# VectorE's share of a memory unit in another order, with mask and maximum of the attention in one instruction

**Profiler page.** One profiled execution on the slowest core, in us unless ns is written; L12 is line 12 of the kernel. 1 busy time (PEld: TensorE's weight loads), 2 busy tenths in 40 slices (PEclk: granted clock), 3 DMA queues, 4 the chain that ended last, 5 costly groups with the idle time before them and its releaser, 6 DMA issues. The chain is left out here.

```text
span 4237.6 us, 58175 instructions
## 1 busy us (share of the span) xinstructions
PE 3598.5 (85%) x17882; PEld 2210.5 (52%) x17882; DVE 3240.3 (76%) x10431; ACT 2207.6 (52%) x4733; POOL 1418.1 (33%) x1565
## 2 busy tenths in 40 slices
PE   3688979797979898599898798899799888798896
PEld 2455555555555555355555455555455555455554
DVE  5475756666666766588988789888788898789886
ACT  3334343434343342366666566666566666666664
POOL 0000000000000000266555455556456556465654
PEclk9888879797979899699999899999899999999998
DMA  4000000000000000111111111111011111111112
GB/s 121 7 1 8 1 7 1 7 1 7 1 8 1 8 1 7 38 55 32 33 51 32 30 52 32 34 55 34 25 55 34 53 33 34 50 34 32 54 32 39
DMA packets 56666, 120.35 MB, mean 28 GB/s; under 512 B 27520, under 2 KB 35968, under 8 KB 53888
## 3 DMA queue, kind: packets, MB, share of 16 engines
q0 software_dynamic: 33280, 68.22, 6.4%
q1 hardware_dynamic: 22896, 46.15, 3.6%
q10 hardware_dynamic: 144, 1.82, 0.1%
HBM read 115.06 MB, written 1.05 MB: 27 GB/s over the span
## 5 line engine op out<-in xcount | busy, mean ns | idle before, releaser
L1652 PE MATMUL ps<-wts,table 128*128 128x384 f32 x4096 | 1542.7, 501 | 0.0
L1726 ACT ACTIVATE exps<-ps,shift 128x768 f32<-128x768 f32 x1024 | 920.7, 900 | 816.6 <-PE ps L1638 751.0
L1770 DVE SCALAR_TENSOR_TENSOR wts<-ps,exps 128x768 f32<-128x768 f32 x1024 | 979.0, 956 | 278.3 <-ACT exps L1726 67.1
L1881 POOL DMA_INDIRECT gathered<-table_rows_dram,rows x1040 | 991.8, 954 | 333.7 <-issue 319.8
L1652 PEld LDWEIGHTS ps<-wts,table 128*128 128x128 f32 x4096 | 775.3, 196 | 358.2 <-issue 32.1
L1638 PE MATMUL ps<-mixes,sel 128*128 128x384 f16 x2048 | 522.1, 338 | 223.9 <-DVE wts L1770 148.4
L2423 POOL IOTA order<- 128x54 int32 x1 | 0.2, 168 | 1727.4 <-PEq L2407 1727.4
L1906 POOL TENSOR_TENSOR gathered<-gathered 128x1024 f32<-128x1024 f32 (+2 forms) x192 | 278.7, 1452 | 686.2 <-DVE row_weights L1869 676.2
L1090 PE MATMUL ps<-path,tree_w 128*128 128x512 f16 x2040 | 485.6, 389 | 1.6 <-ACT path L1216 1.1
L1638 PEld LDWEIGHTS ps<-mixes,sel 128*128 128x128 f16 x2048 | 169.9, 102 | 494.9 <-DVE wts L1770 294.1
L1892 ACT ACTIVATE gathered<-gathered,row_weights 128x128 f32<-128x128 f32 x1024 | 362.5, 394 | 69.6 <-DMA gathered<-table_rows_dram,rows 68.0
(11 more groups left out here) (301 smaller groups left out, 5622.4 us busy)
## 6 DMA issues: line engine op xcount, KB each, us to landing
table<-table_dram SPq DMA_DIRECT2D x9, 2048.0 KB
gathered<-table_rows_dram,rows POOLq DMA_INDIRECT x1040, 2.5
front<-head_dram SPq DMA_DIRECT2D x66, 128.0 KB, 2.1
path<-tree_w_dram SPq DMA_DIRECT2D x16, 512.0 KB, 8.6
room<-win_dram SPq DMA_DIRECT2D x9, 640.0 KB, 3.8
path<-wide_dram SPq DMA_DIRECT2D x1, 1920.0 KB, 12.3
packed<-pack_dram ACTq DMA_DIRECT2D x1, 1774.0 KB, 12.5
wo<-head_dram SPq DMA_DIRECT2D x64, 16.0 KB
```

The costliest lines, as they stand in the source:

```text
L1652: pe.matmul(m.ps[:, 4 + u % 2, 0:NDENSE], m.table[:, table, c * 128:(c + 1) * 128], m.wts[:, (u * CHUNKS + c) % RING, :], start=c == 0, st ...
L1726: a.activation(m.exps[:, at, :], m.ps[:, at, 0:NDENSE], ACT.Exp, bias=m.shift[:, 0:1]).then_inc(s["exp"], 1)
L1770: v.scalar_tensor_tensor(m.wts[:, at, :], m.ps[:, sums, 0:NDENSE], 0.0, m.exps[:, sums, :], ALU.is_ge, ALU.mult).then_inc(s["weights"], 1)
L1881: pool.indirect_dma_start(m.gathered[:, place, r, :], None, m.dram["table_rows"], bass.IndirectOffsetOnAxis(m.rows[:, r:r + 1], 0)).then_i ...
```

**Old kernel.**

| | before |
|---|---|
| median of 3 runs | 4241.4 us (4241.04 to 4243.45) |
| profiled execution | 4239.36 us, span 4237.6 us |
| mean granted TensorE clock | 0.907 of full speed |
| PE busy | 3598.5 us (85%) |
| PE weight load busy | 2210.5 us (52%) |
| DVE busy | 3240.3 us (76%) |
| ACT busy | 2207.6 us (52%) |
| POOL busy | 1418.1 us (33%) |

**Computes.**

```python
def _pk(x, Wq_pk, pk_keys):
    ...
    scores, idx = jax.lax.top_k(sim, PK_TOPK)              # 16 best of 64 keys, for both halves
    index = idx0[..., :, None] + idx1[..., None, :]         # 256 pairs
    score = scores[0][..., :, None] + scores[1][..., None, :]
    final_scores, pk_idx = jax.lax.top_k(score, FINAL_TOPK) # 16 best pairs
    return softmax(final_scores), take_along_axis(index, pk_idx, axis=-1)
...
k = jnp.einsum('bnhk,bnhkd->bnhd', kv_scores, keys_table[ind])
v = jnp.einsum('bnhk,bnhkd->bnhd', kv_scores, values_table[ind])
sim = jnp.where(causal, jnp.einsum('bihd,bjhd->bhij', q, k), neg)
attn = jax.nn.softmax(sim, axis=-1)
out = jnp.einsum('bhij,bjhd->bhid', attn, v)
```

**Modification.** In VectorE's program of a unit, `dve_key_numbers` moves from steps 12 and 15 to step 0 of the next unit, `dve_kv` from step 2 to 1, `dve_row_numbers` from 1 to 2, `dve_less_largest` from 5 to 6, the 8-largest searches from 9 and 10 to 12, and their strikes from 11 and 12 to 14 and 15. `dve_chosen_rows` is in three parts, now at steps 9, 10 and 11 (before: the compare at 6, product and sum at 8), and `dve_row_weights` moves from step 8 to 11. The mask's addition and the maximum, two instructions over 512 elements at steps 5 and 6, become four `tensor_tensor_reduce` over 128 elements at step 5. ScalarE's scaling of the gathered rows moves one step later, to steps 1 to 8. TensorE's turn of the row sum moves from step 14 to step 1 of the next unit.

```diff
             self.link(v, v.tensor_copy(m.places32[:], m.places[:]))
             self.link(v, v.tensor_tensor(m.chosen[:], spread(m.order[:], 1, TOPK), spread(m.places32[:], 2, CANDIDATES),
                                          ALU.is_equal))
+        elif part == 1:
+            self.link(v, v.tensor_tensor(m.chosen[:], m.chosen[:], spread(m.row_numbers[:], 1, TOPK), ALU.mult))
         else:
-            self.link(v, v.tensor_tensor(m.chosen[:], m.chosen[:], spread(m.row_numbers[:], 1, TOPK), ALU.mult))
             if m.backs:
 
                 v.wait_ge(s["rows_scaled"], TOPK * k)
...
         v.tensor_tensor(m.kvT[:], m.ps[:, 4 + q, :], m.factorT[:, q, :], ALU.mult).then_inc(s["kv"], 1)
 
     def dve_masked(self, v, k):
+
         m, s = self.m, self.s
         v.wait_ge(s["kv_turned"], k)
-        v.tensor_tensor(m.msk[:].rearrange("p (b t) -> p b t", b=GS), m.ps[:, 7, :].rearrange("p (b t) -> p b t", b=GS),
-                        spread(m.w["causal"], 1, GS), ALU.add).then_inc(s["masked"], 1)
-
-    def dve_attention_max(self, v, k):
-        m, s = self.m, self.s
-        v.wait_ge(s["masked"], k)
-        self.link(v, v.tensor_reduce(m.amax[:], m.msk[:].rearrange("p (b t) -> p b t", b=GS), AX.X, ALU.max))
+        for b in range(GS):
+            at = slice(b * T, (b + 1) * T)
+            last = v.tensor_tensor_reduce(m.msk[:, at], m.ps[:, 7, at], m.w["causal"], 1.0, LOWEST, ALU.add, ALU.max,
+                                          m.amax[:, b:b + 1])
+        self.link(v, last)
         v.tensor_scalar(m.amax[:], m.amax[:], -F ** -0.5, None, ALU.mult).then_inc(s["attn_max"], 1)
 
     def dve_out(self, v, k, group):
...
                 lay.dve_best16(v, part)
             for second in range(2):
                 lay.dve_places(v, second)
-            for part in range(2):
+            for part in range(3):
                 lay.dve_chosen_rows(v, 1, part)
             lay.dve_floor(v, 1)
             lay.dve_less_largest(v, 0)
...
                 for p in range(PAIRS):
                     for c in (2 * p, 2 * p + 1):
                         lay.pe_sum(pe, u, c)
+                    if u and p == 1:
+                        lay.pe_turn_row_sum(pe, u - 1)
                     for c in (2 * p - LAG, 2 * p + 1 - LAG):
                         if c >= 0:
                             lay.pe_product(pe, u, c)
...
                         lay.pe_out(pe, k)
                     if p == 14:
                         lay.pe_spread_factor(pe, k)
-                    if p == 14:
-                        lay.pe_turn_row_sum(pe, u)
+            lay.pe_turn_row_sum(pe, UNITS - 1)
             for c in range(CHUNKS - LAG, CHUNKS):
                 lay.pe_product(pe, UNITS - 1, c)
 
...
                 k, other = u + 1, (u + 1) % 2
                 for p in range(PAIRS):
                     lay.act_exp(a, u, p)
-                    if p < TOPK // 2:
-                        lay.act_scale_rows(a, u, 2 * p)
+                    if 0 < p <= TOPK // 2:
+                        lay.act_scale_rows(a, u, 2 * p - 2)
                     if p == 4:
                         lay.act_values(a, k)
                     if p == 5:
...
                 for p in range(PAIRS):
                     lay.dve_weights(v, u, p)
                     if p == 0:
+                        if u:
+                            for second in range(2):
+                                lay.dve_key_numbers(v, other, second)
                         lay.dve_candidates(v)
                     if p == 1:
+                        lay.dve_kv(v, k, other)
                         lay.dve_best16(v, 0)
+                    if p == 2:
                         lay.dve_row_numbers(v, (u + 1) % GROUPS == 0)
-                    if p == 2:
-                        lay.dve_kv(v, k, other)
                     if p == 3:
                         lay.dve_best16(v, 1)
                         lay.dve_places(v, 0)
...
                         lay.dve_places(v, 1)
                     if p == 5:
                         lay.dve_masked(v, k)
+                    if p == 6:
                         lay.dve_less_largest(v, other)
-                    if p == 6:
-                        lay.dve_attention_max(v, k)
                         lay.dve_less_threshold(v, other)
-                        lay.dve_chosen_rows(v, k, 0)
                     if p == 7:
                         lay.dve_split(v, k, other)
                     if p == 8:
-                        lay.dve_chosen_rows(v, k, 1)
                         lay.dve_mixes(v)
                         lay.dve_factor(v, k)
+                    if p == 9:
+                        lay.dve_chosen_rows(v, k, 0)
+                    if p == 10:
+                        lay.dve_chosen_rows(v, k, 1)
+                    if p == 11:
+                        lay.dve_chosen_rows(v, k, 2)
                         lay.dve_row_weights(v, k)
-                    if p in (9, 10):
-                        lay.dve_first8(v, k, u % 2, p - 9)
                     if p == 12:
-                        lay.dve_key_numbers(v, u % 2, 0)
-                    if p in (11, 12):
-                        lay.dve_strike8(v, u % 2, p - 11)
+                        lay.dve_first8(v, k, u % 2, 0)
+                        lay.dve_first8(v, k, u % 2, 1)
                     if p == 13:
                         lay.dve_out(v, k, (j * UNITS + (u + groups - 1)) % groups)
                     if p in (14, 15):
+                        lay.dve_strike8(v, u % 2, p - 14)
                         lay.dve_second8(v, p - 14)
-                    if p == 15:
-                        lay.dve_key_numbers(v, u % 2, 1)
+            for second in range(2):
+                lay.dve_key_numbers(v, (UNITS - 1) % 2, second)
 
 
 def last_back(nc, m, lay):
...
         def _(v):
             lay.dve_kv(v, 1, 1)
             lay.dve_masked(v, 1)
-            lay.dve_attention_max(v, 1)
             lay.dve_out(v, 1, lay.groups - 1)
 
 
```

**Predicted.** The prediction took a loop through GpSimd's gathers, ScalarE and VectorE to bound the unit: 0.5 us more over 60 units, 30 us, plus 12 us at pass ends, about +42 us, giving 4283 us, range 4205 to 4315.

**Effect.** New time over old: 1.0197, so slower.

| | before | after |
|---|---|---|
| median | 4242.42 us of 4 runs (4241.04 to 4256.54) | 4327.45 us of 4 runs (4320.73 to 4340.75) |
| profiled execution | 4239.36 us, span 4237.6 us | 4320.73 us, span 4318.9 us |
| DVE busy over the span | 3240.3 us | 3242.7 us |

The ratio of the runs is 1.0197, 95% interval 1.0164 to 1.0229. The direction was right and the size was not: +85 us by the medians against the forecast +42 us, and 4327 us lies above the range's 4315 us. The interval holds 1.02: the kernel is slower beyond doubt, but whether by more than 2% the runs leave open. The granted TensorE clock is no cause of the loss, since it was 0.922 in the profiled execution after and 0.907 before.

A forecast was written before the change was run, and what follows sets the result against it.

The forecast's parts named there:

- a loop over two units that had slack: Row weights, GpSimd's gathers, ScalarE's scaling and exponential, VectorE back to row weights: some 35.3 us before, 37.7 us after.
- the new order without the loop: VectorE's flattened steps alone: unit falls to about 36.2 us, total 4184 us; faster was given 0.22.
- the unit before: Length of a unit before the change, from one start of GpSimd's sum to the next: 37.35 us.
- the time until the last row is there: From GpSimd's start: last gather issued at 26.2 us, landed at 28.7 us, then scaled by ScalarE in about 0.3 us.
- the rest of the loop: From the last row's scaling through exponential and VectorE's weights, compare, product, sum to GpSimd's release: 8.7 us.
- The ends of the passes: Gathers must land before the barrier and are released some 3 us later: 4 times 3 is 12 us.
- a unit becomes 37.7 to 38 us, 0.5 us more: The loop sets the unit's length after the change; over 60 units this costs 30 us.
- The fused mask: VectorE's mask addition and maximum fused: saves perhaps 0.5 us of VectorE's work per unit.

**Why the prediction was right in kind and wrong in size.**

**The main cause, as forecast: the change closes a loop over two units that had slack.** The row weights of the sparse sequence release GpSimd; it adds up rows and issues 16 gathers, the last of which lands 29.0 us after GpSimd's start (26.5 + 2.5) in a unit followed through the trace. ScalarE, in order, scales that row in front of the exponential of step 9; VectorE needs this exponential before its steps 9, 10 and 11, at the end of which the new row weights now stand. In that unit of the changed kernel this adds up to 38.07 us, and the units measured 38.29 us on average against 36.97 us before. ScalarE's wait for the gathered rows went from 68 to 434 us. With VectorE's new order kept and only ScalarE's scaling moved from steps 1 to 8 to steps 3 to 10, the kernel took 4096 us in place of 4327 us; with it at steps 0 to 7 it took 4415 us. With compare, product, sum, row weights and scaling put back in their old places it took 4241 us, as before. The kernel before with only these and the scaling moved took 4404 us, since its two searches still stood inside the loop.

The traces show the same in every unit. From the end of the last row's scaling to GpSimd's next start the changed kernel took 8.6 us in 59 of the 60 intervals inside the passes (8.7 us in the other), whatever the unit's length. In the kernel before, this stretch ran from 6.1 to 8.2 us, so there it was no fixed chain. Even in a unit of 35.70 us of the kernel before, the exponential of step 8, behind the last scaling, had ended 0.65 us before VectorE began that step's weights, so the loop did not set the unit.

**That the new order without the loop would shorten a unit was right, and underrated.** The forecast let VectorE alone bring a unit to about 36.2 us, with its work put at 34 us. With the loop loosened by the later scaling the unit took 34.40 us, and in one such unit VectorE was busy 32.95 of 34.39 us. It waited 136.7 us in front of its weights in the whole execution, and 71.5 us of that are the three waits (23.9, 24.0 and 23.6 us) at the starts of the second, third and fourth pass. The two together, new order and later scaling, are worth 2.6 us per unit, or 146 us (4242.7 to 4096.35); their shares were not separated.

**The first mis-sized term was the unit before.** The forecast took 37.35 us from the one unit whose rows it had read. The mean of the 56 units inside the passes is 36.97 us: units of 35.7 and 36.0 us are among them. That is 0.38 us of the missing 0.82 us per unit.

**The second was the time until the last row is there.** The forecast put the landing at 28.7 us after GpSimd's start and the scaling at 0.3 us, 29.0 us in all, and 8.7 us for the rest of the loop, together 37.7 us. Measured over the 60 intervals inside the passes, the last scaling ended after 29.67 us on average (28.98 to 32.06 us), and the rest took 8.6 us. So the rest was right, and the whole shortfall lies in GpSimd's sum and gathers, which the forecast took as constant from one unit. In 30 of the 60 units one of the 16 issues took 1.24 to 1.33 us in place of 0.94 us; in the kernel before none inside these intervals took over 1.14 us. In the four longest units, one in each pass (40.1 to 40.7 us), the last issue began 27.7 to 28.0 us after the start in place of 26.0 to 26.9 us; in one of them, read row by row, the second issue waited 1.83 us in place of 0.30 us. In seven more (38.7 to 39.7 us) the last gather was issued at its usual time, but its scaling ended 3.9 to 4.5 us after that in place of about 3.0 us. Why single issues and landings are late stays open. In the kernel before, the same stretch varied too (last scaling done after 29.0 to 30.7 us), and the five units in which it was longest (over 30.5 us) took 36.6 to 37.4 us, no more than most. A loop without slack passes on every delay of its members, and the forecast counted on none.

**The ends of the passes were nearly right.** Forecast were 12 us over four passes, since the row weights come some 3 us later in a unit. From the last start of GpSimd's sum in a pass to the first one in the next, the three ends grew by 8.0 us together, 2.7 us each.

**So the step that failed** is "a unit becomes 37.7 to 38 us, 0.5 us more": the units measured 38.29 us and 1.32 us more, 74 us over the 56 units. Counted as the forecast did, from one start of GpSimd's sum to the next, the 60 intervals inside the passes took 79.5 us more in place of 30 us. The range's upper end, 4315 us, allowed for 0.5 us more per unit than forecast and the error was 0.8 us.

**The fused mask saved a little less than said, and changed nothing in the time.** Four fused instructions and their accumulator reads took 0.96 us up to the scaling of the maximum; the two separate ones had taken 0.60 and 0.71 us. So about 0.35 us of a unit was freed where perhaps 0.5 us was forecast. VectorE's busy time over the span did not fall with it (3242.7 us against 3240.3 us); with compare, product, sum and row weights back in their old places and the fused mask kept it was 3234.6 us. The fused mask stands at step 5 and the loop's part of VectorE at steps 9 to 11, so no gain was to be expected from it there; it was not timed alone.

The loop also rests on the 2.5 us from a gather's issue to its landing. The Trainium skill, "DMA: Bandwidth & Descriptors", section "Anatomy of one DMA — SWDGE (gpsimd) path", gives a fixed part of about 2.0 us per transfer plus the bytes' own time. An estimate from that page for one gather (68.22 MB over 1040 gathers, about 64 KB each) is 2.15 us; this trace has 2.5 us in the median, and the measured value is the one used above. The Trainium skill, "Perfetto Trace Analysis", section "DMA Instruction — SWDGE (GPSIMD)", says that such an instruction's row ends when the descriptors are made and not when the data has moved. The trace agrees: an issue's row is 0.95 us long, and the gathered data land 2.5 us after its start.

**What to carry to other kernels.**

When work is moved along a software-pipelined chain, follow the item it produces round to the engine that consumes it: producer's step, transfer, consumer's step, and back to the producer. If this comes near the length of a unit, moving the producer later lengthens the unit unless the consumer moves later as well; here the producer moved three steps, the consumer one, and moving the consumer two steps further turned +2% into -3.5%. When the forecast multiplies a difference of half a microsecond by 60, take the length of a unit, and of each part of the loop, from the mean over many units and not from one.

**What the runs showed of the hardware that was not expected.**

The four fused mask-and-maximum operations appear in the profile as two instructions each (groups of DVE by line, changed kernel; busy us, mean ns):

```profile
L1986 DVE CUSTOM_DVE_ANT_0 msk<-ps,packed 128x128 f32<-128x128 f32 x256 | 58.5, 285 | 2.2 <-PE ps L1665 2.2
...
L1986 DVE DVE_READ_ACCUMULATOR2_ANT amax<- 128x1 f32 x256 | 21.3, 83 | 0.0
```

They overlap. Two of the pairs in VectorE's timeline:

```profile
1930.71 0.28 DVE L1986 CUSTOM_DVE_ANT_0 msk<-ps,packed 128x128 f32<-128x128 f32 x1
1930.92 0.08 DVE L1986 DVE_READ_ACCUMULATOR2_ANT amax<- 128x1 f32 x1
1930.92 0.28 DVE L1986 CUSTOM_DVE_ANT_0 msk<-ps,packed 128x128 f32<-128x128 f32 x1
1931.13 0.08 DVE L1986 DVE_READ_ACCUMULATOR2_ANT amax<- 128x1 f32 x1
```

One pair starts every 0.21 us, less than the 0.285 us of the first instruction alone. So in this row of four a pair cost less time than its first instruction's own duration in the profile.
